# Reordering the end of a fused two-layer attention and feed-forward kernel: third quarter's low-rank work ahead of the last quarter's

**Profile.** How to read it: one execution, slowest core, us unless ns; L and a number is a source line. 1 busy time by engine, 2 the same in 40 slices (tenths; PEclk the granted TensorE clock), 3 DMA queues, 4 the chain that set the end, 5 groups by cost and what they waited for, 6 DMA issues and landing times.

```text
span 202.1 us, 3817 instructions
## 1 busy us (share of the span) xinstructions
PE 191.4 (95%) x1434; PEld 159.6 (79%) x1434; DVE 129.8 (64%) x417; ACT 91.4 (45%) x153; POOL 52.7 (26%) x60
## 2 busy tenths in 40 slices
PE   7989999987999999999999999999999999999983
PEld 5736553332499999999999899999899999966561
DVE  2799766667897997565555470673273466287894
ACT  2265683773534424352448434239524327911401
POOL 4226898003991201740000020103002013002120
PEclk9999999999999999999999999999999999999968
DMA  6999013200000000000000000000000000000000
GB/s 157 375 370 377 3 52 107 52 0 3 0 0 5 0 0 5 2 0 3 0 0 3 0 3 0 0 3 2 26 3 0 2 3 0 18 8 3 0 28 26
DMA packets 4988, 8.28 MB, mean 41 GB/s; under 512 B 413, under 2 KB 3178, under 8 KB 4714
## 3 DMA queue, kind: packets, MB, share of 16 engines
q1 hardware_dynamic: 4394, 7.33, 10.4%
q10 hardware_dynamic: 576, 0.71, 1.3%
HBM read 7.51 MB, written 0.52 MB: 40 GB/s over the span
## 4 chain that ended last, share of the span: by engine, by line
PE 68%; DVE 5%; issue 1%; ACT 0%; DVEq 0%
PE PS L1252 28%; PE PS L1237 8%; PE PS L1238 8%; PE PS L1241 8%; PE PS L1263 2%; PE PS L1353 2%; PE PS L1298 2%; PE PS L999 1%; PE PS L1290 1%; PE PS L1329 1%; PE PS L1348 1%; PE PS L1091 1%; DVE PTs L790 1%; DVE PTs L781 1%; PE PS L1096 1%
## 5 line engine op out<-in xcount | busy, mean ns | idle before, releaser
L401 ACT ACTIVATE H<-PS 128x512 f32<-128x512 f32 x64 | 38.1, 596 | 67.4 <-PE PS L1241 67.1
L1252 PE MATMUL PS<-W2s,H 128*128 128x128 f32 x512 | 68.0, 276 | 0.0
L1252 PEld LDWEIGHTS PS<-W2s,H 128*128 128x128 f32 x512 | 62.7, 191 | 1.7 <-ACT H L401 0.8
L1237 PE MATMUL PS<-Zhi,W1hi 128*128 128x256 f32 x128 | 41.2, 322 | 0.0
L1241 PE MATMUL PS<-Zlo,W1hi 128*128 128x256 f32 x128 | 36.1, 282 | 0.0
L1238 PE MATMUL PS<-Zhi,W1lo 128*128 128x256 f32 x128 | 36.0, 281 | 0.0
L237 POOL TENSOR_TENSOR rstd<-ve,mhalf 128x2 f32<-128x2 f32 x12 | 8.4, 697 | 90.2 <-DVE ve L501 90.2
L752 DVE SCALAR_TENSOR_TENSOR X<-PS,gate,X 128x128 f32<-128x128 f32 x64 | 19.4, 345 | 13.4 <-PE PS L1252 13.3
L1237 PEld LDWEIGHTS PS<-Zhi,W1hi 128*128 128x128 f32 x128 | 24.4, 191 | 1.1 <-issue 0.8
L1238 PEld LDWEIGHTS PS<-Zhi,W1lo 128*128 128x128 f32 x128 | 24.3, 190 | 0.0
L1241 PEld LDWEIGHTS PS<-Zlo,W1hi 128*128 128x128 f32 x128 | 24.1, 188 | 0.0
(11 more groups left out here) (188 smaller groups left out, 300.7 us busy)
## 6 DMA issues: line engine op xcount, KB each, us to landing
Wst<-up SPq DMA_DIRECT2D x8, 256.0 KB, 6.0
W2s<-down SPq DMA_DIRECT2D x2, 1024.0 KB, 11.9
C1s<-c SPq DMA_DIRECT2D x1, 749.0 KB, 8.1
W1s<-w SPq DMA_DIRECT2D x1, 585.0 KB, 9.4
X<-x SPq DMA_DIRECT2D x2, 256.0 KB, 5.1
out<-X SPq DMA_DIRECT2D x4, 128.0 KB, 1.8
C0s<-c ACTq DMA_DIRECT2D x1, 356.0 KB, 6.1
ctx<-ctx SPq DMA_DIRECT2D x1, 308.0 KB, 6.9
```

Of the source, the lines that this page charges most:

```text
L401: nc.scalar.activation(H[:, u % NH, :], PS[:, u % 2, :], ACT.Silu).then_inc(silu_ok, 1)
L1237: nc.tensor.matmul(to, hi, Zhi[:, columns_of(q)], start=(i == 0), stop=False)
L1252: last = nc.tensor.matmul(PS[:, 2 + n % NY, t * P:(t + 1) * P], H[:, u % NH, i * SQ + t * P:i * SQ + (t + 1) * P], W2s[:, e, 2 * pair + i, :],
```

**Old kernel.**

| | before |
|---|---|
| median of 3 runs | 204.06 us (203.89 to 204.63) |
| profiled execution, its time | 203.85 us |
| its span in the trace | 202.1 us |
| TensorE busy | 191.4 us (95%) |
| VectorE busy | 129.8 us (64%) |
| ScalarE busy | 91.4 us (45%) |
| GpSimd busy | 52.7 us (26%) |
| mean granted TensorE clock | 0.987 |

**Computes.**

```python
x = x + L0_xattn(layernorm(x), ctx, ctx, Wq, Wk, Wv, Wo)
x = x + L0_ffn(layernorm(x), W1, W2, Wr)
x = x + L1_xattn(layernorm(x), ctx, mask, rms_scale, q_w, kv_w, out_w)
x = x + L1_ffn(layernorm(x), W, Wp, bp, sim, temp, Wd0, Wu0, ..., Wd3, Wu3)

def L1_ffn(x, W, Wp, bp, sim, temp, ...):
    base = einsum('bcd,od->bco', x, W)
    proj = l2norm(x @ Wp.T + bp, axis=1)
    logits = proj @ l2norm(sim, axis=0) * exp(min(temp, CLAMP_MAX))
    lw = softmax(logits, axis=1)
    ret = where(arange(E) == argmax(lw, axis=1), lw, 0.0)
    l = stack([(x @ d.T) @ u.T for d, u in zip(downs, ups)])
    return base + sum(ret * l)
```

**Modification.** On VectorE, `residual1(2)` and `norm_stats(3, 2)` come ahead of `norm_stats(2, 3)`; `lengths(2)` comes ahead of the two `subtract_max`; `margins(2)` and `base_residual(2)` ahead of the two `last_normalise`; `weights_one(2)` ahead of `residual1(3)`. GpSimd's inverse roots swap to match. On TensorE `transposes(3, 2)` comes ahead of `q1_proj(3)` and `projections(2)` ahead of `nat1(3)`; the fill products are dealt out anew (2, 3, 2 become 1, 4), and two of them are put ahead of `transposes(3, 3)`.

```diff
@@ GpSimd
             low_rank_power(1)
+            inverse_root(3, 2)
             inverse_root(2, 3)
-            inverse_root(3, 2)
             proj_norms(2)
@@ VectorE
             gated(E * NQ - 1)
+            residual1(2)
+            norm_stats(3, 2)
             norm_stats(2, 3)
-            residual1(2)
             rotate(3)
-            norm_stats(3, 2)
+            lengths(2)
             subtract_max(3, 0)
             subtract_max(3, 1)
-            lengths(2)
             choose_one(2)
+            margins(2)
+            base_residual(2)
             last_normalise(0)
             last_normalise(1)
-            margins(2)
-            base_residual(2)
+            weights_one(2)
             residual1(3)
             norm_stats(3, 3)
-            weights_one(2)
             finish(2)
             lengths(3)
             choose_one(3)
@@ TensorE
             transposes(2, 3)
-            keep_clock(2)
+            transposes(3, 2)
             q1_proj(3)
-            transposes(3, 2)
-            keep_clock(3)
+            projections(2)
+            keep_clock(1)
             nat1(3)
-            projections(2)
-            keep_clock(2)
+            keep_clock(4)
             turn(3, 0)
             turn(3, 1)
             last_values(0)
@@ TensorE
             last_out1(0)
             last_product(2)
             last_out1(1)
+            keep_clock(2)
             transposes(3, 3)
             keep_clock(2)
             projections(3)
```

**After the run.** New time over old: 0.9978, so close to no change.

The change took the kernel from a median of 204.04 us (22 runs) to 203.76 us (22 runs), ratio 0.9978 with a 95% interval of 0.9967 to 0.9988. It is faster by about a fifth of a per cent, clear of noise and within 0.5%. The ratio isn't that of the two medians, which lie 0.28 us or 0.14% apart. The span in the trace went from 202.1 to 201.6 us, the mean granted clock from 0.987 to 0.999.

A forecast was written before the change was run, and what follows sets the result against it. The prediction took VectorE, nearly full and on the chain of waits, to bound the last 22 us, with TensorE mostly waiting or turning fill. Its terms, -0.2 and -0.25, summed to 0.45 us: 203.6 us, range 203.0 to 204.3.

The forecast's parts named there:

- Rotation 0.3 us later: VectorE ahead of the rotation: about 1.16 us of statistics go into a 0.86 us hole, rotation about 0.3 us later.
- First normalising about 0.1 later: VectorE ahead of the first normalising: lengths (1.1) leave, margins and base (0.9) enter; 0.3 - 1.1 + 0.9, about 0.1 later.
- Last residual 0.2 us earlier: VectorE behind the first normalising: only 0.55 us of weights left where 0.9 stood; last residual about 0.2 us earlier.
- Lengths another 0.25 earlier: Last quarter's lengths: two fill products probably hold TensorE's clock, lengths wait for the inverse root, 0.25 us earlier still.
- The way to the other side: Later rotation delays turnings and normalisings by 0.3 us; half-clock fill holds the last turning as much again: about 204.6 us.
- The other half of that way: VectorE's later rotation delays turnings and normalisings by its full 0.3 us.

The follow-up runs named there:

- the two partial orders: The change, fill included, with margins, base and weights put back (ratio 0.9990), and with the third quarter's lengths put back (1.0057), each against the kernel before.

**Why the prediction came out near the time, and where its terms were off.**

The prediction gave 203.6 us; measured was 203.76. Its sum was 0.45 us, and the end of the program became 0.44 us shorter in the trace, but two of its terms were too large and one was missing, so it is in part luck that the sum came so close. The medians of the two kernels lie only 0.28 us apart.

**Main cause.** The change gains in two places. First, the last quarter's low-rank lengths (VectorE's first step on the projections) start 0.31 us earlier, because VectorE's work for the third quarter moved into stretches in which it would wait: the statistics into the wait ahead of the rotation, the lengths into the wait for the scores, margins and base into the wait for the values, the weights into the wait for the last out product. Second, the last gated rows (TensorE's transposes of the low-rank parts that VectorE has gated) start 0.28 us after the gating begins instead of 0.43, because the clock no longer falls to 0.50 there: the six fill products queued ahead of them took 1.64 us instead of 2.14. Of the 0.44 us, the fill alone, put into the kernel before, brought 0.24 (0.11 at the lengths, 0.13 behind the gating); the order on top of it brought the other 0.20. The order without that fill brought all of it (18.69 us from the last gated expert to the finish) in one trace in which the clock held, with two fill products instead of six ahead of the gated rows, and lost 0.16 us (19.30) in one in which it fell, with all six. These shares come from single traces, at 203.96 us for the fill alone (ratio 0.9981, 0.9961 to 1.0) and 204.02 us for the order without that fill, six products left (0.9988, 0.9966 to 1.0009); the medians agree in direction but don't tell the parts from each other.

**Rotation 0.3 us later, said to follow from 1.16 us of statistics in a hole of 0.86.** The size was right (182.87 became 183.16), the account was not. The 1.16 us ran up to the start of the inverse root on GpSimd; on VectorE's own list the statistics take 0.87 us (181.41 to 182.28), which fills the 0.86 us that VectorE had idled ahead of the rotation. The 0.29 us is a wait that the step left out: moved to the front, the third quarter's residual waits 0.29 us for its out product on TensorE. That the two errors cancel is luck.

**First normalising about 0.1 later, since lengths leave and margins and base come in.** Right: 189.10 became 189.20. It hung on the lengths. With only the lengths put back behind the maxima, the normalising came 10.16 us after the last gated expert instead of 9.14, and the kernel took 205.46 us. The step counted VectorE's list alone and was near a second limit: with margins and base left behind the normalising it came after 9.11 us, held by the values on TensorE, so more room on VectorE would have brought nothing.

**Last residual 0.2 us earlier, since 0.55 us of weights stand where 0.9 of margins and base stood.** The direction was right, the size was off: 0.13. The step counted VectorE's list alone. With the weights done, VectorE still idled 0.19 us for the last out product, which had become the limit. That the late moves are what pays here is shown by putting margins, base and weights back: the residual then came 12.47 us after the last gated expert (12.38 before, 12.26 with the change), and VectorE idled 0.74 us ahead of the normalising instead.

**Lengths another 0.25 earlier, since two fill products hold the clock and the projections no longer end last.** This step was mis-sized and its cause too simple. Beyond the residual's 0.13, the lengths gained 0.19 (0.32 in all by their starts, 195.01 to 194.69). The limit that it named was the right one: the inverse root ends at 194.60. But the lengths start 0.09 us behind its end, where they stood 0.04 behind the projections' before; that is most of what is missing. The clock alone couldn't have given it: with the fill alone the lengths gained 0.11 us, because the inverse root ended at 194.84 and VectorE itself was at the finish of the third quarter until the lengths; taking the weights out of the way was needed too. And the order without that fill reached the lengths as early as the change did (14.64 us after the last gated expert, against 14.63), since the clock fell only behind the projections in that trace.

**The term that was missing.** The prediction stopped at the lengths. It named half-clock fill ahead of the last turning only as a danger, though the kernel before already paid for it: its fill ran to 197.72, and the gated rows started 0.15 us later than they do at the full clock. This 0.13 to 0.15 us is what made up for the two terms that were too large.

**The way to the other side,** half-clock fill that holds back the last gated rows, is real. With the new order but without the two fill products, the clock fell from about 194.7 to 198 us, six fill products took 2.91 us, the gated rows started 0.73 us after the gating began instead of 0.28, and the end was 19.30 us, longer than the 19.14 before. The other half of that way, a rotation whose 0.3 us delays everything behind it, wasn't met: the first normalising came 0.10 us later. With the fill the clock stayed at 1.00 up to the last products in all five traces that have it (the change twice, the fill alone, the two partial orders); without it, it fell in two of three. The mean clocks of single executions agree: 0.993 or more in all 58 of the change, of the fill alone and of the change with margins, base and weights put back, but 0.990 or less in 23 of 56 of the kernel before. It isn't a guarantee: with the fill but the third quarter's lengths put back, three of ten were at 0.990 or less. The Trainium skill, in "TensorE: Matmul & The Clock Gate", Part 1, says that the throttled state is the default and activity releases it; the traces of the two kernels agree, with 0.17 us busy in 192 to 193 ahead of a clock of 0.50 before, and 0.87 us ahead of 1.00 after. One idle microsecond doesn't settle it, though: with the lengths put back TensorE was busy 0.11 us in 191 to 192, and the clock stayed at 1.00 up to 200.

**What stays open.** How much of the 0.22% is due to the clock. The mean clock of an execution doesn't say where in the span it fell; in a trace in which it was low only behind the last products the mean is 0.993. The 13 executions of the kernel before at 0.999 or more have a median of 204.02 us (203.87 to 204.62), the 11 of the change 203.79 us (203.39 to 204.49), which fits a gain of the order at a held clock; but they are picked by their outcome, and the mean clock doesn't order the times (five executions of the kernel before at 0.993 or 0.994 took 203.33 to 203.69 us). Open too is whether a shorter fill ahead of the gated rows would save the loss at a fallen clock. In the new order without the two fill products, with two instead of six ahead of the gated rows (204.0 us, ratio 0.9987, 0.9965 to 1.0008) the clock held in the trace; three other executions have a mean clock of 0.979 or 0.980 and took 203.98 to 204.22 us, while with six the three at 0.988 or 0.989 took 204.27 to 205.0 us. That points to a saving, but they are few, and all but one have no trace.

**What to carry to other kernels.**

When work is moved into a wait, write down for each step which engine ends last once the work is gone: a gain ends at the next limit (here VectorE still idled 0.19 us for a product on TensorE), and work moved to the front may start a wait of its own (here 0.29 us, ahead of the third quarter's residual). Fill that keeps a clock up stands in the same queue as real work, so it should end, at half clock too, before what it precedes is released; what six products cost at half clock is shown (2.91 us of fill, gated rows 0.45 us later), what a shorter fill saves is not. Moves of a fraction of a microsecond are read in the trace from a point ahead of the edit (here the last gated expert, which itself moved by 0.5 us between executions) and not from the median alone.

**What the runs showed of the hardware that was not expected.**

The clock isn't set by the list of instructions alone. Two kernels with the same order, neither with fill ahead of the last turning, have the same TensorE list up to the second of the last fill products, of which one issues six and the other two. That last fill starts at 195.10 us with six and at 194.93 us with two; with six the clock fell to 0.50 at about 194.7, ahead of the point where the lists part, and with two it stayed at 1.00 up to 199. The fall also came with TensorE busy: 0.93 us in 193 to 194, right before it, behind 0.48 us in 192 to 193. And a nearly idle microsecond can pass without one: 0.11 us busy in 191 to 192 with the lengths put back, clock 1.00 up to 200. The Trainium skill says in "TensorE: Matmul & The Clock Gate", Part 1, that the moment at which the clock rises under steady products varies from run to run; these traces show such a difference for a fall.
